# A table of slots made in two parts, with the first six slots known before the dispatch ends

**Profile.** How to read it: one execution, slowest core, us unless ns; L and a number is a source line. 1 busy time by engine, 2 the same in 40 slices (tenths; PEclk the granted TensorE clock), 3 DMA queues, 4 the chain that set the end, 5 groups by cost and what they waited for, 6 DMA issues and landing times.

```text
span 857.5 us, 17960 instructions
## 1 busy us (share of the span) xinstructions
PE 699.7 (82%) x5201; PEld 654.3 (76%) x5201; DVE 586.8 (68%) x1939; ACT 493.4 (58%) x898; POOL 530.8 (62%) x559
## 2 busy tenths in 40 slices
PE   4477877704999999997878889898857999999991
PEld 3476776603999999996767777777746999999991
DVE  6778775701557777786788888888783557676662
ACT  4364443202777777777547566655322777777770
POOL 1457777772777777775055555555463777777774
PEclk9787978965999999999689999899987999999996
DMA  9222211212344455552011111101013346656654
GB/s 283 93 71 80 66 53 52 90 66 60 100 143 129 139 166 154 168 158 89 1 35 42 33 45 38 40 32 45 32 54 103 98 137 184 186 179 192 183 154 129
DMA packets 61634, 87.85 MB, mean 102 GB/s; under 512 B 12834, under 2 KB 43428, under 8 KB 61540
## 3 DMA queue, kind: packets, MB, share of 16 engines
q1 hardware_dynamic: 44260, 51.02, 20.9%
q0 software_dynamic: 17280, 35.69, 12.3%
HBM read 43.75 MB, written 42.91 MB: 101 GB/s over the span
## 4 chain that ended last, share of the span: by engine, by line
PE 56%; DVE 22%; POOL 8%; issue 7%; DMA 3%; ACT 3%; SPq 1%; POOLq 0%; DVEq 0%; ACTq 0%
PE y_bank L813 13%; POOL x_rows L463 7%; PE g_bank L675 6%; PE g_bank L676 5%; PE g_bank L677 5%; PE u_bank L676 5%; PE u_bank L675 5%; PE u_bank L677 5%; DVE stats L940 3%; PE tr_bank L689 2%; DVE h L998 2%; PE y_bank L875 2%; PE route_bank L788 2%; PE tr_bank L788 2%; PE y_bank L740 2%
## 5 line engine op out<-in xcount | busy, mean ns | idle before, releaser
L463 POOL DMA_INDIRECT x_rows<-send,send_to x256 | 249.2, 973 | 199.0 <-issue 72.2
L473 POOL DMA_INDIRECT y_rows<-send,y_to x284 | 278.0, 979 | 117.0 <-issue 72.3
L574 ACT ACTIVATE slot_gu<-w_gu 128x1024 fp32r x142 | 150.4, 1059 | 47.8 <-issue 46.0
L1240 DVE TENSOR_TENSOR h<-silu_g,u_bank 128x512 f32<-128x512 f32 x142 | 97.6, 687 | 115.3 <-ACT silu_g L588 110.8
L813 PE MATMUL y_bank<-w_dn,h 128*128 x1136 | 150.0, 275 | 0.1
L813 PEld LDWEIGHTS y_bank<-w_dn,h 128*128 128x128 f32 x1136 | 138.9, 191 | 0.4 <-issue 0.4
L675 PE MATMUL g_bank<-xT_hi,slot_gu 128*128 128x256 f32 x284 | 93.0, 328 | 0.5
L588 ACT ACTIVATE silu_g<-g_bank 128x512 f32<-128x512 f32 x142 | 82.3, 579 | 1.7 <-PE g_bank L677 1.7
L675 PE MATMUL u_bank<-xT_hi,slot_gu 128*128 128x256 f32 x284 | 80.6, 284 | 0.0
L677 PE MATMUL u_bank<-xT_hi,slot_gu 128*128 128x256 f32 x284 | 80.6, 284 | 0.0
L676 PE MATMUL u_bank<-xT_lo,slot_gu 128*128 128x256 f32 x284 | 80.6, 284 | 0.0
(11 more groups left out here) (200 smaller groups left out, 1630.3 us busy)
## 6 DMA issues: line engine op xcount, KB each, us to landing
send<-x_rows SPq DMA_DIRECT2D x142, 130.0 KB
y_pair<-y_rows SPq DMA_DIRECT2D x32, 512.0 KB
y_rows<-send,y_to POOLq DMA_INDIRECT x284
x<-x_in SPq DMA_DIRECT2D x16, 256.0 KB, 7.0
x_rows<-send,send_to POOLq DMA_INDIRECT x256, 2.3
out<-x SPq DMA_DIRECT2D x16, 256.0 KB
w_raw<-w_experts SPq DMA_DIRECT2D x9, 256.0 KB, 3.3
x_rows<-pad SPq DMA_DIRECT2D x16, 130.0 KB, 2.6
```

The lines of the kernel that those rows point to most:

```text
L463: pool.indirect_dma_start(x_rows, bass.IndirectOffsetOnAxis(ap=send_to[b % SEND_TO_RING][:, w, k:k + 1], axis=0), send[ring_of(f, t)][:, w ...
L473: pool.indirect_dma_start(y_rows, bass.IndirectOffsetOnAxis(ap=y_to[k][:, j:j + 1], axis=0), y_out[k][:, j, :], None).then_inc(y_sent[k], 16)
L574: act.activation(slot_gu[n % 2][:].rearrange("p a n -> p (a n)"), w_gu[:, bass.ds(e, 1)].rearrange("p e a n -> p (e a n)").bitcast(F32), A ...
L1240: dve.tensor_tensor(h[par][0][:], silu_g[par][:], u_bank[par][:], ALU.mult).then_inc(slot_h_done, 1)
```

**Timings so far.**

- time, median of 3: 861.21 us
- profiled execution: its own time, its span: 859.53 us, 857.5 us
- busy PE / DVE / ACT / POOL: 699.7 / 586.8 / 493.4 / 530.8 us
- table complete (its last step starts) in f = 0 / f = 1: 168.8 / 649.9 us

**Task.**

```python
def _L0_ffn_ref(x, ...):
    shared = einsum(silu(x @ shared_gate.T) * (x @ shared_up.T), shared_down)
    probs = sigmoid(einsum('bsh,eh->bse', x, router_w) + routing_bias)
    scores, indices = top_k(probs, 2)
    scores = scores / sum(scores)
    w = zeros((t, 8)).at[arange(t)[:, None], indices].add(scores)
    g = silu(einsum('th,ehi->tei', xf, gate_w))
    u = einsum('th,ehi->tei', xf, up_w)
    combined = einsum('tei,eih,te->th', g * u, down_w, w)
    return shared + combined

x = x + 0.5 * ffn(layernorm(x))
x = x + attention(layernorm(x))      # phi = silu + 1, kv = phi(k)^T v, 16 heads
x = x + 0.5 * ffn(layernorm(x))
```

**Patch.** The table is made twice. Once the first four tiles are routed, 19 steps on narrow tables (blocks that are full by then) give the first six slots and how many blocks of each expert they take (`taken`); once all tiles are routed, 17 steps give the other slots, with the counts raised to `taken`. The table goes to partition 0 as integers by two small DMAs instead of by two transposes and two copies. SyncE loads the rows of slots 0 to 5 as soon as tiles 0 to 11 have been sent, and the others as before once all have. Rows and results of slots now lie in the send buffers of tiles 10 and 11, and 12. In the dispatch of f = 0 the first part stands after the tails of tiles 4 and 5; in the middle two steps of it stand in each of ten turns. The last `down_shared` moves behind the transposes of slot 0, and in the last turn of the middle the product with u goes ahead of most of the table. The bound of slots after which the y of tiles 0 to 3 is complete rises.

```diff
 OUT_OF_RANGE = -1e30
 PAD_BLOCKS = 2 * ROUTED - 1
 ROUND = 1.5 * 2.0 ** 23
-TABLE_PARTS = 15
-TABLE_STEPS = TABLE_PARTS + 2
+FIRST_SLOTS, COUNTED = 6, 4
+FIRST_STEPS, TABLE_STEPS = 19, 36
+FIRST_TABLE = 16
+ROWS_TILE, RESULTS_TILE = 10, 12
...
+        slot_int = sb("slot_int", [P, 2], I32)
+        taken = sb("taken", [P, ROUTED])
...
-        rows = [send[i // 4].rearrange("p w s d -> p (w s) d")[:, JS * (i % 4):JS * (i % 4 + 1), :] for i in range(ROW_RING)]
-        y_out = [send[2].rearrange("p w s d -> p (w s) d")[:, JS * i:JS * (i + 1), 0:P] for i in range(OUT_RING)]
+        def send_pairs(f, t):
+            return send[(f * tiles + t) % SEND_RING].rearrange("p w s d -> p (w s) d")
+
+        rows = [[send_pairs(f, ROWS_TILE + i // 4)[:, JS * (i % 4):JS * (i % 4 + 1), :] for i in range(ROW_RING)]
+                for f in range(2)]
+        y_out = [[send_pairs(f, RESULTS_TILE)[:, JS * i:JS * (i + 1), 0:P] for i in range(OUT_RING)] for f in range(2)]
...
         def last_slot(f, t):
 
-            return (PICKS * TT // ROWS) * (BATCHES[f][BATCH_OF[f][t]][-1] + 1) + ROUTED - 2
+            full = PICKS * TT // ROWS
+            last_tile = BATCHES[f][BATCH_OF[f][t]][-1]
+            bound = full * (last_tile + 1) + ROUTED - 2
+            return min(bound + FIRST_SLOTS, full * COUNTED + ROUTED - 2) if last_tile < COUNTED else bound
 
         def first_add(f, t):
 
             return last_slot(f, t) + LEAVE + 2 * (t - BATCHES[f][BATCH_OF[f][t]][0])
+
+        def tables_count(f, s):
+
+            return (2 * f + (1 if s < FIRST_SLOTS else 2)) * 32
...
+            def load_tables(f, first, last):
+                sp.wait_ge(table_step, f * TABLE_STEPS + (FIRST_TABLE if first == 0 else TABLE_STEPS))
+                for k, table in enumerate((row_table, w_table)):
+                    sp.dma_start(table[0:1, first:last], slot_int[first:last, k:k + 1]).then_inc(tables_loaded, 16)
+                sp.wait_ge(tables_loaded, tables_count(f, first))
+
             def load_rows(f, s):
                 n = slot_of(f, s)
                 row = sp.value_load(row_table[0:1, s:s + 1], min_val=0,
                                     max_val=ROUTED * region + (ROUTED - 2) * ROWS)
                 wait_count(sp, y_out_done, n - ROW_RING + 1)
-                sp.dma_start(rows[n % ROW_RING], x_rows[bass.ds(row, ROWS)].rearrange("(p j) d -> p j d", j=JS)
...
             for f in range(2):
-                sp.wait_ge(table_step, f * TABLE_STEPS + 1)
+                load_tables(f, 0, FIRST_SLOTS)
+                for t in range(ROWS_TILE + 2):
+                    sp.wait_ge(sent[ring_of(f, t)], sent_count(f, t))
+                for s in range(FIRST_SLOTS):
+                    load_rows(f, s)
+                sp.wait_ge(table_step, f * TABLE_STEPS + FIRST_STEPS + 1)
                 for e in range(ROUTED):
                     end = sp.value_load(pad_table[0:1, e:e + 1], min_val=e * region, max_val=(e + 1) * region - ROWS)
                     sp.dma_start(x_rows[bass.ds(end, ROWS)].rearrange("(p j) d -> p j d", j=JS),
                                  pad[:, e]).then_inc(padded, 16)
-                sp.wait_ge(table_step, (f + 1) * TABLE_STEPS)
+                load_tables(f, FIRST_SLOTS, slots)
                 sp.wait_ge(padded, (f + 1) * ROUTED * 16)
                 sp.wait_ge(nobody_region, 16)
                 for t in range(tiles - SEND_RING, tiles):
                     sp.wait_ge(sent[ring_of(f, t)], sent_count(f, t))
                 loads = [t for t in range(tiles) if last_slot(f, t) + LEAVE < slots]
                 stores = [t for t in range(tiles) if first_add(f, t) + LEAVE - 3 < slots] if f else []
-                for s in range(slots):
+                for s in range(FIRST_SLOTS, slots):
                     load_rows(f, s)
...
             def slot_weights(f, s):
                 n = slot_of(f, s)
+                if s in (0, FIRST_SLOTS):
+                    act.wait_ge(tables_loaded, tables_count(f, s))
...
@@ -585,12 +613,12 @@
                 n = slot_of(f, s)
                 act.wait_ge(slot_g_psum, n + 1)
                 wait_count(act, slot_h_done, n - 1)
+                if s == 0:
+                    act.wait_ge(h_done, 2 * (f + 1) * tiles)
                 act.activation(silu_g[n % 2][:], g_bank[n % 2][:], ACT.Silu).then_inc(slot_silu_done, 1)
 
             def slot_stage(f):
                 act.wait_ge(split_lo, split_expert(ROUTED))
-                act.wait_ge(table_step, (f + 1) * TABLE_STEPS)
-                act.wait_ge(h_done, 2 * (f + 1) * tiles)
...
@@ -766,26 +794,16 @@
                         transpose_x((FFN, f, ahead[1]))
                     if len(ts) > 1:
                         gate_up_tile(f, ts[1])
-                        if not ahead:
-                            tables(f)
                         down_shared(f, ts[0])
                     if len(ahead) > 1:
                         router(f, ahead[1])
-                down_shared(f, tiles - 1)
-
-            def tables(f):
-
-                pe.wait_ge(table_step, f * TABLE_STEPS + TABLE_PARTS)
-                for k in range(2):
-                    last = pe.transpose(route_bank[0:1, k * P:(k + 1) * P], slot_sum[:, k:k + 1], ident[:])
-                last.then_inc(tables_psum, 1)
...
                 wait_count(pe, y_out_done, n - 1)
+                if s == 0:
+                    pe.wait_ge(shared_added, (f + 1) * tiles)
                 for j in range(JS):
                     for c in range(HALVES):
                         last = pe.matmul(y_bank[par][:, j * P:(j + 1) * P],
@@ -817,8 +837,9 @@
                 last.then_inc(slot_y_psum, 1)
 
             def slot_stage(f):
-                pe.wait_ge(shared_added, (f + 1) * tiles)
+                pe.wait_ge(route_step, batch_no(f + 1, 0) * ROUTE_STEPS)
                 slot_transpose(f, 0)
+                down_shared(f, tiles - 1)
                 for s in range(slots):
...
-                        if i - LAG_G == tiles - 1:
-                            tables(1)
-                    if 0 <= i - LAG_G - 1 < tiles:
+                    if 0 <= i - LAG_G - 1 < tiles - 1:
                         down_shared(1, i - LAG_G - 1)
...
+                early = BATCH_OF[f][COUNTED - 1] + 1
                 for n in range(first, last):
+                    whole = n >= FIRST_STEPS
+                    k = n - FIRST_STEPS if whole else n
+                    nb = len(BATCHES[f]) if whole else early
...
+                    if n == 0:
+                        dve.wait_ge(route_step, batch_no(f, early) * ROUTE_STEPS)
+                    elif n == FIRST_STEPS:
+                        dve.wait_ge(route_step, batch_no(f + 1, 0) * ROUTE_STEPS)
                     if n > 0:
                         dve.wait_ge(table_step, f * TABLE_STEPS + n)
-                    if n == 0:
+                    if whole and k == 0:
                         op = dve.tensor_copy(pad_table[:], filled[0:1, nb, :])
...
+                    if not whole and k == 1:
+                        op = dve.scalar_tensor_tensor(out=blocks[:, width:more], in0=filled[:, nb, :], scalar=0.5 * (ROWS - 1),
+                                                      in1=region_start, op0=ALU.subtract, op1=ALU.subtract)
+                    if k == 2:
+                        op = dve.tensor_scalar(blocks[:, 0:more], blocks[:, 0:more], 1.0 / ROWS, ROUND, ALU.mult, ALU.add)
+                    if k == 3:
+                        op = dve.tensor_scalar(blocks[:, 0:more], blocks[:, 0:more], ROUND, None, ALU.subtract)
+                    if k == 4:
+                        limit = taken[:] if whole else blocks[:, width:more]
+                        op = dve.tensor_tensor(grid(blocks[:, 0:width]), grid(blocks[:, 0:width]),
+                                               limit.unsqueeze(1).to_broadcast([P, nb + 1, ROUTED]), ALU.max if whole else ALU.min)
...
+                    if whole and k == 12:
                         op = dve.tensor_scalar(cell_value[:, 0, n_cells:n_cells + 1], opened[:, width - 1:width], -float(ROWS),
                                                float(ROUTED * region), ALU.mult, ALU.add)
-                    if n == 12:
...
-                    if n == TABLE_PARTS:
-                        dve.wait_ge(tables_psum, f + 1)
-                        op = dve.tensor_copy(row_table[:], route_bank[0:1, 0:slots])
-                    if n == TABLE_PARTS + 1:
-                        op = dve.tensor_copy(w_table[:], route_bank[0:1, P:P + slots])
...
+                    if k == (16 if whole else 15):
+                        wait_count(dve, tables_loaded, tables_count(f, 0) - (0 if whole else 32))
+                        op = dve.tensor_copy(slot_int[:], slot_sum[:])
+                    if n == 16:
+                        op = dve.tensor_scalar(partly[:, ROUTED - 1:width], opened[:, ROUTED - 1:width], float(FIRST_SLOTS), None,
+                                               ALU.min)
```

(94 more changed lines are left out.)

**Predicted.** Where the change acts, GpSimd's indirect DMAs were taken to bound the kernel. The sum was 861.2 - 13.5 (first seam) - 6 (second seam) + 0.5 (table steps) = 842; predicted 842.5 us, range 837 to 850.

**Outcome.** Faster: a run takes 0.87% less time than it did.

| | before | after |
|---|---|---|
| time, median of 36 runs each | 858.86 us | 850.33 us |
| profiled execution: its own time, its span | 859.53 us, 857.5 us | 849.85 us, 848.1 us |

The ratio of the times is 0.9913, with a 95% interval of 0.9895 to 0.993: 0.9% faster, 7.5 us by the ratio and 8.5 by the medians. The forecast was 842.5 us (837 to 850), about 19 us less than the 861.2 it started from.

What follows compares the result with a forecast made beforehand.

Steps and rivals of the forecast that it cites:

- GpSimd would go from the rows of the dispatch to the results without a gap: First seam: GpSimd passes from dispatch rows to result rows at 200.5 without waiting; 13.5 us gained.
- set the end of the stage alone: First slot stage: GpSimd, lagging TensorE with its result scatters, sets the end of the stage.
- 7 scatters behind and not 11: First slot stage before the change: GpSimd lags TensorE by 11 issues, about 14 us, at 386.
- six slots done: First seam: TensorE has six slots, 15.2 us, done when slot 6's rows land near 206, so it can follow.
- nothing but the seams and the table steps would change: Whole kernel: the sum counted only -13.5 and -6 us at the seams and +0.5 us for table steps.
- the small DMAs at nothing: Slot table: two small table DMAs fall behind six loaded slots, with no time counted for them.
- the result ring of four might stop TensorE: First seam: it gives only 8 us; with routing delayed 16 us, time about 863 us; slower given 0.03.
- the second seam gives 6 us: Middle to second pass: slot 0's gate matmuls at about 652 instead of 658.0, so 6 us gained.
- 19 more table steps cost 0.5 us: Dispatch and middle: 4 us more VectorE work, hidden in dispatch by GpSimd's queue; 0.5 us counted as cost.

**Why the forecast gained twice what the kernel did.**

The main cause: the change also moved the loads of y (the results of the slots, read back to be added to x) of the first tiles to later slots, and so put a stall into each slot stage that took back about two thirds of what the rest of the change gave. After the change, y of tiles 1, 2 and 3 is loaded at slots 28, 30 and 30, from a ring of two buffers; the load of tile 3 waits in SyncE's queue for the second addition of tile 1 at slot 29, and the rows of slot 31 are behind it. TensorE transposes those before it goes on with slot 30. The step from slot 29 to 30 takes 8.54 us in the first pass and 9.09 in the second, where 2.53 is normal. With the loads of y of three tiles, and their additions, moved by 2 to 4 slots and nothing else changed, the kernel took 832.4 us beside 860.6 for the kernel before; with the raised bounds alone put into the kernel before, it took 874.0. With the whole change but the early row loads it took 880.0, so the overlap is what the change gains by.

- **That GpSimd would go from the rows of the dispatch to the results without a gap, for 13.5 us: right, and given back.** GpSimd's wait of 13.6 us at the first seam, from dispatch to slots, fell to 0.3. In the kernel with the loads of y spaced out, the first slot stage (to the silu of its last slot, ScalarE's activation, one a slot) ends 13.8 us earlier than before. In the kernel as changed it ends only 5.5 us earlier. Two readings behind this term were off. GpSimd did not set the end of the stage alone: TensorE was busy 171.40 of 172 us, at 2.53 us a slot against GpSimd's 2.54, and at 386 it had not finished either. Its last product ended at 391.4, GpSimd's last scatter started at 399.1, 7 scatters behind and not 11. And TensorE had not six slots done when the rows of slot 6 landed, but five, for slot 5 stood behind the transposes of slot 6. It was enough: GpSimd had four results to send, and its one longer wait was 1.08 us.
- **That nothing but the seams and the table steps would change: this is the step that failed.** The sum had terms for the first seam, the second seam and the added table steps, the small DMAs at nothing, and none for the raised bounds, which stood in the diff; it took the slot stages to run on as before. The bounds keep y from being read before it is written: with six blocks moved to the front, the picks of a tile can be up to six slots later. What was not asked is when each load would be free to go. In the first pass before, the two loads at slot 30 needed the buffers of tiles 0 and 1, whose additions ran at slots 18/19 and 22/23, long before. After, these additions run at 24/25 and 28/29, and SyncE comes to slot 30 when the result of slot 24 has just been written (262.2 us; ScalarE is at slot 26). So it stands until 271.5, and its lead in row loads is spent. TensorE, without the rows of slot 31, then waits 5.53 us, and works at the lower of its two clocks for the next 5.2. Over both passes the stage times, first to last silu, are 19.8 us longer than with the loads spaced out.
- **That the result ring of four might stop TensorE (the forecast's way to a slower kernel): not seen.** In the kernel with the loads of y spaced out no wait of TensorE over 0.5 us is left in either slot stage from slot 6 on. GpSimd's pace (two scatters of 0.97 us with 0.3 behind each) and TensorE's 2.53 us a slot fit together.
- **That the second seam gives 6 us: right in kind, half in size.** From the last slot of the first pass to the first slot of the second it gave 12.3 us. Counted from the end of the first slot stage, routing ended 3.2 us sooner, and slot 0's silu followed it by 11.0 us instead of 20.0. Of those 9, 5.6 lie ahead of the next-to-last `down_shared` (the product with u no longer stands behind the table) and 3.4 behind it (no load to wait for). The forecast had 6 because it put slot 0 behind the last additions and the whole table one after the other on VectorE; the table was done while TensorE ran `down_shared`, at 640.1, and slot 0's gate matmuls began at 641.1. The 3.2 us are not shown to be the change's. From one tile to the next the middle mostly takes 13.8 us, and now and then 15.3: twice in the trace before, never in the one after, but three times in the kernel with the loads spaced out, which has the same table code and whose routing ended only 1.8 us sooner. Why a turn takes the longer time is open.
- **That 19 more table steps cost 0.5 us: no cost to be seen.** VectorE is 4.9 us busier over the span (591.7 against 586.8), near the 4 us that were counted. Its wait for the attention in the middle fell from 4.9 us in ten turns to 1.3 in three, and routing did not end later.

That the time missed the range by so little, 850.33 us against an upper end of 850, is luck. The stall, which had no term, cost 18 us or more, and the second seam gave 6 more than its term; with the stall taken out the kernel runs at 832.4 us, below the range.

The account, in the profiled executions: first pass -5.5, middle and second seam -12.3, second pass +8.8, together -9.0 us; the medians differ by 8.5. With the loads of y spaced out the same account reads -13.8, -12.4, -0.5, together -26.6, where 28.2 us were measured by the medians and 27.1 between the profiled executions.

The stall comes from the order in the queue: the rows of slot 31 could have gone when the result of slot 25 was written, at 263.6, and went at 272.74. The Trainium skill has the rule behind it in "DMA: Bandwidth & Descriptors", section "Anatomy of one DMA — SWDGE (gpsimd) path": a semaphore wait is done by the sequencer that issues, before the transfer is handed over, and the DMA engines do not wait. The section is about DMAs issued by GpSimd. The trace agrees for SyncE's queue too: the load of y went out at 271.5, when VectorE's addition ended, and the rows behind it from 272.74.

**What to carry to other kernels.**

When a change shifts a bound or an offset that only guards correctness, list for each load in the queue which event frees it, in units of the loop, before and after, and look for one that is freed later than the queue's lead. SyncE's queue, issued in program order, passed the wait of one load on to everything behind it, so a load that depends on a late consumer should not stand before the prefetches of the busiest engine. And a gain at a seam must be followed to the end of the stage: here, of the 13.6 us won at 200 us, 8.1 were lost again by 283 us. When rows come late, look also at which slot an engine stops: TensorE, which transposes one slot ahead, stopped at slot 5 for the rows of slot 6, and at slot 30 for those of slot 31.

**What the runs showed of the hardware.**

A row load of 130 KB issued just behind a 512 KB load of y took 3.29 and, at another place, 4.45 us in the chain of waits, against 2.04 and 2.13 us for the first row loads of the kernel before. So in the second pass 1.2 us of the stall was the slower transfer, beside the 9 us that its issue was late.

After the pause between the early slots and the others, and again after each stall, TensorE ran at the lower of its two clocks for a while. Windows of the kernel after (stretch, length, busy of TensorE, its weight loads, VectorE, ScalarE and GpSimd, granted clock, DMA share, GB/s):

```profile
169.00:182.00 13.00, 11.82 (x100) 11.63 (x100) 6.80 (x18) 8.32 (x13) 9.96 (x11) 1.00 0.42 139
182.00:203.00 21.00, 0.00 (x0) 0.00 (x0) 0.56 (x3) 0.00 (x0) 16.02 (x17) 0.58 0.18 57
203.00:209.00 6.00, 5.52 (x26) 5.52 (x27) 1.62 (x4) 2.03 (x4) 4.58 (x5) 0.50 0.48 124
209.00:215.00 6.00, 6.00 (x52) 6.00 (x51) 2.92 (x9) 4.25 (x8) 3.91 (x5) 0.97 0.31 90
```

The early slots had the full clock (1.00, 2.4 GHz). TensorE then did nothing for 21 us, and in the next 6 us the granted clock was 0.50 (1.2 GHz): 26 matmul records where the following 6 us have 52. The step to slot 6 was 4.69 us for it. This is no new cost of the change: in the kernel before, after its idle time of 31 us, the granted clock was 0.50 from 204.8 to 209.0 and 0.62 in the next 3 us. New is that it came back in each slot stage: after the wait of 5.53 us, 0.50 from 275.8 to 281.0, and in the second pass, after a wait of 5.75 us, 0.54 from 722.0 to 725.0.
